# A two-layer graph kernel: a graph product moved between two output products, a norm rounded by halves, and a router split around the units

### What does this kernel compute?

```python
# layer 0
xn = layernorm(x)
x = x + (adj @ (xn @ W.T + b)) / adj.sum(-1) + (z @ W_out + b_out)     # z: linear attention of xn
h = layernorm(x)                                                       # "ln1"
idx, sc = top1(softmax(h @ Wg + bg))
x = x + sc * (relu(h @ W1[idx] + b1[idx]) @ W2[idx] + b2[idx])         # 8 experts
# layer 1
xn = layernorm(x)                                                      # "ln2"
x = x + graph(xn @ weight) + bias + attention(xn)
h = layernorm(layernorm(x)) * g + b                                    # "ln4"
logits = (h @ Wr) @ codebook.T / TEMP                                  # router, top 2 of 64 experts
x = x + moe(h, logits) + shared(h) + ffn(layernorm(moe + shared))
```

### What was edited?

In layer 0 the graph product of token tile 1 moves from ahead of both output products to between them, the transposes of ln1's tile 0 move into the second output product, and three matmuls that only kept TensorE busy are dropped. VectorE's sums and weight remainders are put in another order to match, with the expert biases' cut moved earlier and into other buffers (kf, qf in place of v). The copies of the bias rows, which were loaded in two and three pieces over cleared tiles, are laid out on the host and loaded whole. In layer 1 ScalarE rounds ln2's tile 0 in two halves; half a unit product moves ahead of a transpose of ln4; the router's remainder matmuls come behind the second unit product's `early`, and the codebook product behind that product's `after_low`.

```diff
-        b2_hi, b2_lo = v_hi[0:P, 0:D], v_lo[0:E1 + 1, 0:D]
-        cT_hi, cT_lo = v_hi[0:P, D:D + T], v_lo[0:E1 + 1, D:D + T]
+        b2_hi, b2_lo = kf_hi[:, 0:D], kf_lo[0:E1 + 1, 0:D]
+        cT_hi, cT_lo = qf_hi[:, 0:T], qf_lo[0:E1 + 1, 0:T]
...
-            sp.wait_ge(sem("cleared"), 1)
-            for a in (0, REST_ROW):
-                sp.dma_start(rows[a:a + UNIT_ROW + 1, ROW_V1, :], rows0).then_inc(sem("rows0_in"), 16)
+            sp.dma_start(rows[0:STACK, ROW_V1, :], rows0).then_inc(sem("rows0_in"), 16)
             load(2)
-            sp.wait_ge(sem("cleared"), 2)
-            for a in (0, 32, 64):
-                sp.dma_start(b2s[a:a + E0, :], b2_0).then_inc(sem("b2_0_in"), 16)
+            sp.dma_start(b2s[:, :], b2_0).then_inc(sem("b2_0_in"), 16)
...
             for tt in range(NT):
                 turn("z", tt)
-            aggregate("agg0_done", 0, 1)
...
             for tt in range(NT):
                 row_sum(bank[2 + tt], 0)
-            for tt in range(NT):
-                pe.wait_ge(sem("z_hi"), nth("z_hi", tt + 1))
-                grouped(bank[2 + tt][:, :], token_parts(v_hi, v_lo, OUT0, tt), "a", "z_lo", tt + 1, False)\
-                    .then_inc(sem("o_done"), 1)
+            mixes = [token_parts(v_hi, v_lo, OUT0, tt) for tt in range(NT)]
+            pe.wait_ge(sem("z_hi"), nth("z_hi", 1))
+            grouped(bank[2][:, :], mixes[0], "a", "z_lo", 1, False).then_inc(sem("o_done"), 1)
+            aggregate("agg0_done", 0, 1)
+            pe.wait_ge(sem("z_hi"), nth("z_hi", 2))
+            early(bank[3][:, :], mixes[1], "a", False)
+            turn("ln1", 0)
+            after_low(bank[3][:, :], mixes[1], "a", "z_lo", 2).then_inc(sem("o_done"), 1)
...
             row_sum(bank[2], 1)
-            turn("ln1", 0)
-            keep_clock(3, 0, adj_hi[:, 0, :])
             logits0(0)
...
-            pe.wait_ge(sem("ln2_hi"), nth("ln2_hi", 1))
-            early(bank[0][:, :], first, "a")
+            for h in range(2):
+                pe.wait_ge(sem("ln2_hi"), nth("ln2_hi", h + 1))
+                early(bank[0][:, :], first[2 * h:2 * h + 2], "a", h == 0)
             turn("ln2", 1)
...
             early(bank[2][:, :], units[0][0:2], "a")
-            turn("ln4", 1, True)
             pe.wait_ge(sem("ln4_hi_act"), 4)
             early(bank[2][:, :], units[0][2:4], "a", False)
+            turn("ln4", 1, True)
             after_low(bank[2][:, :], units[0], "a", "ln4_lo", 1).then_inc(sem("units0"), 1)
             pe.wait_ge(sem("ln4_hi_act"), 6)
             pe.wait_ge(sem("ln4_hi_dve"), 2)
-            router()
+            router(False)                      # hi by hi, lo by hi
             early(bank[3][:, :], units[1], "a")
+            router(True)                       # the tokens' remainder
+            after_low(bank[3][:, :], units[1], "a", "ln4_lo", 2).then_inc(sem("units0"), 1)
             pe.wait_ge(sem("codebook_in"), 16)
             pe.wait_ge(sem("rT"), 1)
...                                             # logits = rT by codebook
-            after_low(bank[3][:, :], units[1], "a", "ln4_lo", 2).then_inc(sem("units0"), 1)
...  ScalarE
+            act.wait_ge(sem("kv_done"), nth("kv_done", 1))
+            high("b2_0", b2_hi[0:96, :], b2s[0:96, :], "b2_0_in", 16)
             high_block(4)
             high_block(5)
...
                 if tt == 0:
-                    act.wait_ge(sem("o_done"), nth("o_done", 2))
-                    high("b2_0", b2_hi[0:96, :], b2s[0:96, :], "b2_0_in", 48)
                     high_block(6)
...
-            for tt in range(NT):
-                high_turned("ln2", xT_hi, tt)
+            for h in range(2):
+                high("ln2", tile_of(xT_hi, 0)[:, 2 * h:2 * h + 2, :], tile_of_bank(6)[:, 2 * h:2 * h + 2, :], "ln2_turned", 1)
+            high_turned("ln2", xT_hi, 1)
...  VectorE
-            dve.memset(rows[0:64, ROW_V1, :], 0.0).then_inc(sem("cleared"), 1)
-            dve.memset(b2s[:, :], 0.0).then_inc(sem("cleared"), 1)
...
-            for tt in range(NT):
+            def mixed0(tt):
                 dve.wait_ge(sem("agg0_done"), nth("agg0_done", tt + 1))
                 dve.scalar_tensor_tensor(out=base[:, tt, :], in0=bank[tt][:, :], scalar=degr[:, tt:tt + 1],
                                          in1=xs[:, tt, :], op0=ALU.mult, op1=ALU.add).then_inc(sem("mixed0"), 1)
-            low_block(3)
...
+            mixed0(0)
+            low_half(UP0, 0)
             for tt in range(NT):
                 dve.wait_ge(sem("o_done"), nth("o_done", tt + 1))
                 dve.wait_ge(sem("mixed0"), tt + 1)
                 dve.tensor_tensor(xs[:, tt, :], bank[2 + tt][:, :], base[:, tt, :], ALU.add).then_inc(sem("x1"), 1)
                 stats("ln1", x_tiles[tt], tt, "x1", tt + 1)
-                if tt == 1:
+                if tt == 0:
+                    mixed0(1)
+                else:
                     low_ln1(0)
                 normalize("ln1", x_tiles[tt], tt, xn_tiles[tt])
+                if tt == 0:
+                    low_half(UP0, 1)
+                    low("b2_0", b2_hi[32:64, :], b2s[32:64, :], b2_hi[32:64, :])
...
             gate_pick(0)
-            low("b2_0", b2_hi[32:64, :], b2s[32:64, :], b2_hi[32:64, :])
             low_block(4)
...
                 else:
-                    low_turned("ln2", xT_lo, xT_hi, 0)
+                    low("ln2", tile_of(xT_lo, 0), tile_of_bank(6), tile_of(xT_hi, 0), 2)
                 normalize("ln2", x_tiles[tt], tt, xn_tiles[tt])
-            low_turned("ln2", xT_lo, xT_hi, 1)
+            low("ln2", tile_of(xT_lo, 1), tile_of_bank(7), tile_of(xT_hi, 1), 3)
```

More of the change, by code:

```diff
@@ L136 @@
     "bn": LN, "mv": LN, "var": LN, "rstd": LN, "xn": NORMS,
-    "turned": NORMS, "hi": tuple(c for c in CUTS if c[0] != "ln4"), "lo": CUTS,
+    "turned": NORMS, "hi": tuple((c[0], 3) if c[0] == "ln2" else c for c in CUTS if c[0] != "ln4"), "lo": CUTS,
     "f": (("q", 1), ("k", 1), ("kv", 2), ("k1", 2), ("q1", 2), ("v1", 2)),
@@ L763, in _ @@
             first = token_parts(xT_hi, xT_lo, GNN1, 0)
-            pe.wait_ge(sem("ln2_hi"), nth("ln2_hi", 1))
-            early(bank[0][:, :], first, "a")
+            for h in range(2):
+                pe.wait_ge(sem("ln2_hi"), nth("ln2_hi", h + 1))
+                early(bank[0][:, :], first[2 * h:2 * h + 2], "a", h == 0)
             turn("ln2", 1)
             after_low(bank[0][:, :], first, "a", "ln2_lo", 1).then_inc(sem("s_done"), 1)
-            pe.wait_ge(sem("ln2_hi"), nth("ln2_hi", 2))
+            pe.wait_ge(sem("ln2_hi"), nth("ln2_hi", 3))
             pe.wait_ge(sem("x2"), 2)
@@ L859, in _, with router @@
             grouped(bank[3][:, :], token_parts(v_hi, v_lo, PROJ1, 1), "a", "y1_lo", 2).then_inc(sem("p1_done"), 1)
-            def router():
+            def router(rest):
                 parts = [(st_hi[:, ST_RF + kt * E1:ST_RF + (kt + 1) * E1], st_lo[:, ST_RF + kt * E1:ST_RF + (kt + 1) * E1],
                           xT_hi[:, kt * T:(kt + 1) * T], xT_lo[:, kt * T:(kt + 1) * T]) for kt in range(KT)]
-                grouped(bank[4][0:E1, 0:T], parts, "b", "ln4_lo", 2).then_inc(sem("r_done"), 1)
+                if rest:
+                    after_low(bank[4][0:E1, 0:T], parts, "b", "ln4_lo", 2).then_inc(sem("r_done"), 1)
+                else:
+                    early(bank[4][0:E1, 0:T], parts, "b")
             units = [token_parts(xT_hi, xT_lo, FFN1, tt) for tt in range(NT)]
@@ L1041, in _ @@
                 if j == 30:
-                    high("rows", wide_hi[0:STACK, 1024:1024 + D], rows[0:STACK, ROW_V1, :], "rows0_in", 32)
+                    high("rows", wide_hi[0:STACK, 1024:1024 + D], rows[0:STACK, ROW_V1, :], "rows0_in", 16)
                 if j == 31:
@@ L1780 @@
     cols = np.zeros((P, COLS), np.float32)
-    rows0 = np.zeros((UNIT_ROW + 1, D), np.float32)
-    rows0[0], rows0[1], rows0[UNIT_ROW] = w["L0_gnn_b"], w["L0_mix_b_out"], w["L0_ffn_b1"].reshape(E0 * DFF)
+    rows0, b2_0 = np.zeros((STACK, D), np.float32), np.zeros((96, D), np.float32)
+    for a in (0, REST_ROW):
+        rows0[a], rows0[a + 1], rows0[a + UNIT_ROW] = w["L0_gnn_b"], w["L0_mix_b_out"], w["L0_ffn_b1"].reshape(E0 * DFF)
+    for a in (0, 32, 64):
+        b2_0[a:a + E0] = w["L0_ffn_b2"]
     b1 = np.concatenate([interleaved(b[:, :, None]) for b in w["L1_ffn_b1"].reshape(-1, D // DFF, DFF)])
@@ L1799 @@
                            w["L1_ffn_bf2"]]),
-        "codebook": w["L1_ffn_codebook"].T, "b2_0": w["L0_ffn_b2"], "b2_1": w["L1_ffn_b2"],
+        "codebook": w["L1_ffn_codebook"].T, "b2_0": b2_0, "b2_1": w["L1_ffn_b2"],
         "wf2": w["L1_ffn_Wf2"],
```

### Where does the old version spend its time?

One profiled execution on the slowest core, in us unless ns is written; L12 is line 12 of the kernel. 1 busy time (PEld: TensorE's weight loads), 2 busy tenths in 40 slices (PEclk: granted clock), 3 DMA queues, 4 the chain that ended last, 5 costly groups with the idle time before them and its releaser, 6 DMA issues.

```text
span 264.6 us, 4310 instructions
## 1 busy us (share of the span) xinstructions
PE 256.6 (97%) x1571; PEld 223.7 (85%) x1571; DVE 209.6 (79%) x403; ACT 136.7 (52%) x210; POOL 17.2 (7%) x29
## 2 busy tenths in 40 slices
PE   6999999999999999999989999999999999999994
PEld 5999988887776799998878989989898898989872
DVE  7889799899899699868788899996676868684053
ACT  6478745767444347685155975434554544442031
POOL 3100000000100037000030000000000000000020
PEclk9999999999999999999999999999999999999999
DMA  5997331004434259504402645875364640000002
GB/s 123 396 395 258 135 118 43 2 0 159 160 120 140 99 192 306 179 2 159 159 0 74 246 151 206 290 308 168 152 239 156 235 159 0 0 0 0 2 0 81
DMA packets 7664, 37.12 MB, mean 140 GB/s; under 512 B 1601, under 2 KB 1857, under 8 KB 3681
## 3 DMA queue, kind: packets, MB, share of 16 engines
q1 hardware_dynamic: 7504, 36.89, 39.4%
q10 hardware_dynamic: 144, 0.03, 0.1%
HBM read 36.40 MB, written 0.52 MB: 140 GB/s over the span
## 4 chain that ended last, share of the span: by engine, by line
PE 88%; DVE 6%; DMA 2%; issue 1%; ACT 1%; SPq 0%; DVEq 0%; ACTq 0%
PE bank L429 21%; PE bank L430 20%; PE bank L431 20%; PE bank L497 6%; PE bank L447 3%; PE bank L496 3%; PE bank L436 3%; PE bank L509 3%; PE bank L438 3%; DMA raw<-stream 2%; PE bank L472 2%; DVE w_lo L1229 1%; PE bank L932 1%; PE bank L944 1%; DVE bnst L1204 1%
## 5 line engine op out<-in xcount | busy, mean ns | idle before, releaser
L1229 DVE TENSOR_TENSOR w_lo<-raw,w_hi 128x2048 fp32r<-128x2048 f32 x29 | 66.1, 2287 | 12.3 <-ACT w_hi L977 12.3
L977 ACT ACTIVATE w_hi<-raw 128x2048 fp32r<-128x2048 f32 x30 | 57.2, 1915 | 18.9 <-PE bank L431 18.9
L429 PE MATMUL bank<-xT_hi,w_hi 128*128 128x256 f32 x176 | 50.5, 287 | 0.0
L430 PE MATMUL bank<-xT_lo,w_hi 128*128 128x256 f32 x176 | 49.6, 282 | 0.0
L431 PE MATMUL bank<-xT_hi,w_lo 128*128 128x256 f32 x176 | 49.6, 282 | 0.0
L429 PEld LDWEIGHTS bank<-xT_hi,w_hi 128*128 128x128 f32 x176 | 33.6, 191 | 0.8 <-DVE w_lo L1229 0.3
L430 PEld LDWEIGHTS bank<-xT_lo,w_hi 128*128 128x128 f32 x176 | 33.6, 191 | 0.4
L431 PEld LDWEIGHTS bank<-xT_hi,w_lo 128*128 128x128 f32 x176 | 33.6, 191 | 0.0
L429 PE MATMUL bank<-w_hi,wide_hi 128*128 128x512 f32 x80 | 31.9, 398 | 0.0
L1078 ACT ACTIVATE fa<-bank,colsb 128x256 f32<-128x256 f32 x40 | 16.7, 476 | 29.2 <-PE bank L431 29.2
L431 PE MATMUL bank<-w_hi,wide_lo 128*128 128x512 f32 x80 | 31.6, 395 | 0.0
(11 more groups left out here) (340 smaller groups left out, 545.4 us busy)
## 6 DMA issues: line engine op xcount, KB each, us to landing
raw<-stream SPq DMA_DIRECT2D x31, 1024.0 KB, 4.8
raw<-stream SPq DMA_DIRECT2D x8, 256.0 KB, 6.0
xs<-x SPq DMA_DIRECT2D x2, 256.0 KB, 5.3
rows<-rows SPq DMA_DIRECT2D x1, 512.0 KB, 6.5
rows<-rows SPq DMA_DIRECT2D x1, 256.0 KB, 5.5
out<-xs SPq DMA_DIRECT2D x1, 256.0 KB, 2.0
out<-xs SPq DMA_DIRECT2D x2, 128.0 KB, 2.4
b2s<-b SPq DMA_DIRECT2D x1, 128.0 KB, 8.7
```

The lines of the kernel that those rows point to most:

```text
L429: pe.matmul(o, a_hi, b_hi, start=first, stop=False)
L430: pe.matmul(o, a_hi, b_lo, start=False, stop=False)
L977: act.activation(w_hi[i % SLOTS][:, :], raw[:, r % RAWS, :], ACT.Copy).then_inc(sem("hi_cut"), 1)
L1229: dve.tensor_tensor(w_lo[i % SLOTS][:, :], raw[:, raw_index(i) % RAWS, :], f32(w_hi[i % SLOTS][:, :]), ALU.subtract).then_inc(sem("raw_use ...
```

### How long did it take before?

| | before |
|---|---|
| time, median of 3 runs | 266.75 us (266.21 to 266.92) |
| time of the profiled execution | 266.39 us |
| its span | 264.6 us |
| TensorE busy | 256.6 us (97%) |
| VectorE busy | 209.6 us (79%) |
| ScalarE busy | 136.7 us (52%) |
| chain that ended last | TensorE 88%, VectorE 6% |

### What was expected?

TensorE was taken as busy almost throughout, with VectorE as full in the first layer's expert part. Gains of 0.1, 0.15 and 0.65 sum to 0.9: 266.75 becomes 265.9 us, range 265.1 to 266.9.

### Faster or slower?

The edit hardly moved the run time (+0.20%).

| | before | after |
|---|---|---|
| time, median of 15 runs | 266.45 us (266.17 to 266.92) | 266.89 us (266.63 to 267.73) |
| ratio of the times | | 1.0020, 95% interval 1.0012 to 1.0027 |
| time of the profiled execution | 266.39 us | 267.34 us |
| its span | 264.6 us | 265.4 us |
| TensorE busy | 256.6 us | 257.8 us |

The change makes the kernel slower, by 0.44 us. The totals of the page say little about it. It is the timeline, cut at instructions that both kernels have, that tells where the time went.

What follows compares the result with a forecast made beforehand.

Steps and rivals of the forecast that it cites:

- 0.1 in layer 0: First layer's expert part: of the 1 us freed on TensorE, 0.1 us counted as gained at the last weight remainder.
- 0.15 from the norm rounded in halves: Second layer: the product starts about 0.25 us earlier, but its next turn needs norm 1, bound by VectorE; gain 0.15.
- 0.65 around the router: Second layer: the second norm's wait (0.60) filled, ScalarE's copy (0.35) covered, that norm's turn 0.2 later; gain 0.65 us.
- its place for the second sum: First layer, VectorE: the second sum was seen to start near 69.8 in place of 68.86.
- the two remainders between norm 0 and the second sum: First layer, VectorE: half a weight remainder (1.2 us) and the expert bias's remainder (0.68) added ahead of the second sum.
- that limit: Second layer, norm by halves: the product's next turn needs norm 1, which is bound by VectorE.
- The 0.35 us ahead of the codebook product: Second layer, router: ScalarE's copy of the router result in front of the logits, to be covered by the units' rest.
- behind it the chain is TensorE's: Second layer, behind the second norm's turn: TensorE sets the chain, so the router's 0.65 us should last to the end.

### Why was the prediction wrong?

The forecast was 265.9 us, 0.85 below the 266.75 of three runs, from three gains: 0.1 in layer 0, 0.15 from the norm rounded in halves, 0.65 around the router. The kernel became 0.44 us slower. Its 266.89 us lie at the upper edge of the stated range (265.1 to 266.9), and a change within 0.3% either way had been given a chance of 0.40; the direction and the reasons were wrong.

**The main cause: a shared count in an order that the change broke.** In layer 0 the first output product was to be followed at once by VectorE's sum and the norm, while TensorE went on with the moved graph product. But both kinds of product are counted on one semaphore, and the sum waits for the count that it would have if both graph products were done. TensorE now issues one of them behind the output product, so the wait ends with that graph product, at 66.47 us in place of 65.09. VectorE stood idle for 2.05 us ahead of the sum, 1.4 of them for the graph product alone, and all of layer 0 behind it moved. With the graph products counted on a semaphore of their own, and nothing else touched, the kernel took 265.23 us beside 266.10 of the kernel before, a ratio of 0.9963 where the changed kernel has 1.0020, and layer 0 shrank from 25.32 to 23.95 us. The step that failed is the start of the first sum: the forecast has no term for it, and its place for the second sum holds only if the first begins when its product ends. The wait's number was in the kernel's text, in a table of counts that the change edits for one norm and leaves as it was for these products; the rows could not show a wait that did not yet exist.

**VectorE's order in layer 0: the delay as forecast, the end of the layer not.** The prediction said that the two remainders between norm 0 and the second sum (1.2 and 0.68 us) make that sum about 0.94 us late and the second norm 0.8, that 0.7 comes back, that VectorE then runs without a break, and that 0.1 is gained at the end of the layer. Measured from VectorE's half weight remainder at the end of the attention, which both kernels have, the second sum of the kernel with the count mended comes at 69.44 - 59.45 = 9.99 us, 0.90 later than before (68.86 - 59.77 = 9.09), and the layer's last sum 0.33 late (83.40 - 59.45 = 23.95 against 83.39 - 59.77 = 23.62). The delay is right, and the term at the end is off by 0.43 us, in two parts. By the prediction's own figures VectorE is 0.8 - 0.7 = 0.1 late where it counts 0.1 as gained: with VectorE busy without a break, time freed on TensorE can't bring that place forward. And the second norm's last step comes 1.15 us late, not 0.8 (72.32 - 59.45 = 12.87 against 71.49 - 59.77 = 11.72): on top of the sum's 0.90, VectorE waits 0.44 us there for GpSimd's power, which takes 0.95 us where it took 0.55. Timeline of the kernel before, the same norm and the layer's last sum:

```profile
70.76 0.55 POOL L379 TENSOR_TENSOR rstd<-ve,mhalf 128x1 f32<-128x1 f32 x1 [2.39 <-DVE ve L1211]
70.88 0.69 DVE L1221 TENSOR_TENSOR xT_lo<-fb,xT_hi 128x512 fp32r<-128x512 f32 x1 [0.20 <-ACT xT_hi L986]
...
71.49 0.54 DVE L1216 TENSOR_SCALAR xn<-xs,mv,rstd 128x512 f32<-128x512 f32 x1
...
83.39 0.69 DVE L1512 TENSOR_TENSOR xs<-bank,xs 128x512 f32<-128x512 f32 x1
```

**The halves of the norm: 0.15 forecast, none kept.** With layer 1's changes alone, the product starts 0.21 us earlier, and the transposes behind it stand 6.82 us after layer 0's last sum as they did before, because VectorE's norm 1 ends 6.76 us after that sum in both kernels. The prediction named that limit and still counted a part.

**The router: 0.65 forecast, 0.11 kept.** TensorE does get through the router's stretch faster: from ln4's first transposes to the first matmul of the block behind the codebook product it takes 145.18 - 135.30 = 9.88 us, where it took 144.00 - 133.39 = 10.61, and to the place where it could enter the expert loop 157.71 - 135.30 = 22.41, where it took 156.43 - 133.39 = 23.04. So 0.63 us were gained on TensorE up to the loop, the size that was forecast, but from one place and not from two. That place is the wait for the second norm: the transposes started 0.99 us after the matmul ahead of them (135.75 to 136.74) and now start 0.23 after it (138.58 to 138.81). The 0.35 us ahead of the codebook product were no wait for ScalarE's copy, as the prediction read them: that copy had ended at 140.65 + 0.38 = 141.03, the product started at 142.38, and 0.36 us of the same idle time stand in the row after.

The step that failed is "behind it the chain is TensorE's". The codebook product went behind another product's remainder matmuls, so VectorE got its logits 145.29 - 135.30 = 9.99 us after the transposes, 0.31 later than before (143.07 - 133.39 = 9.68). From the logits VectorE makes the shares that TensorE needs at the entrance of the expert loop. In the kernel before they were ready at 155.48 + 0.43 = 155.91 and TensorE came at 156.43, half a microsecond of room. With the change they are ready at 157.31 + 0.43 = 157.74, TensorE could have come at 157.71, and it starts at 158.12. Measured from the transposes, the shares come only 0.08 us earlier than before (22.44 against 22.52), TensorE 0.63. The shares are just 0.03 us too late; what fills the rest of the 0.41 is not shown (the profile puts 0.25 us down to issue). In all four kernels with the router's edits the loop starts 0.34 to 0.38 us after the shares, in the three without them it follows the matmul ahead without a gap. With the router alone put back into the changed kernel, the stretch up to the loop's first activation is 0.14 us longer, not 0.65.

**What the prediction did not weigh: the loads.** Five small transfers over cleared tiles became two whole ones. The prediction has no term for them. Put alone into the kernel before they gave 265.30 us beside 266.26, a gain of 0.96 us, larger than any of the three that were forecast, and all of it at the other end of the kernel, in the tail behind the last store (1.80 us in place of 2.91).

**The sum.** By the traces, after less before, each stretch from one instruction that both kernels have to the next: layer 0 from that half remainder to its last sum 1.70, of it 1.37 the shared count (25.32 - 23.95) and 0.33 the rest of the new order; from there to ln4's first transposes -0.15; the router, from those to the first activation of the expert loop, -0.11; the experts to the last store's issue 0.06; the tail behind it -1.06. That is 0.44 us, and 0.44 was measured. The 0.15 in the stretch to ln4 stands only in the four kernels with the changed layer 0, and the halves alone do not bring it (50.00 us with layer 1's changes alone); its cause stays open. That the kernel with the count mended ends near the forecast is chance: it gets there by the loads, not by the terms of the forecast.

### What carries over to other kernels?

Where several events share one counting semaphore, the order in which they are issued is part of every wait on it. Whoever moves an instruction has to move its place in the count, or give it a count of its own; a trace shows the slip as a wait that ends with an operation whose result nobody there reads. A gain on the busiest engine can be lost where it next meets another: here 0.63 us were gained on TensorE, VectorE's shares had 0.5 us of room at the loop, and 0.11 us were kept. That room can be read from the trace before the change. And an edit that looks like tidying, such as fewer and larger loads at the start (0.96 us here), deserves its own measurement.

### What was not expected of the hardware?

Five small loads in place of two whole ones near the start of the program lengthen the tail behind a store some 250 us later. In the four traces of kernels with whole loads the tail behind the last store's issue is 1.80 to 1.86 us, in the three with small loads 2.62 to 2.91. The last store's transfers land 1.9 us after their issue in the four and 2.4 us in the three (medians of each trace). The program behind the stores is the same. Which of the differences does it (the number of transfers, the rows of each, the memsets and waits that went with them) was not taken apart.

GpSimd's power for the second norm of layer 0, the same instruction on 128x1 values, takes 0.94 to 0.95 us in the four kernels with the changed layer 0 and 0.55 in the three others. One difference stands beside it: VectorE's remainder xT_lo, made from fb and xT_hi, starts 0.15 us ahead of the power in the kernel with the count mended (71.19 and 71.34) and 0.12 us behind it in the kernel before (70.88 and 70.76). Whether this order is the reason was not tested.

The start of the program differs by 0.7 us between executions: VectorE's half remainder starts at 59.44 to 60.13, and the whole difference is there by the first matmuls of the second group of edges (7.21 to 7.89 us; 52.22 to 52.24 us later the half remainder in all seven traces). TensorE's first long matmuls are unlike too, but their length alone does not set the start: the kernel with the loads put back has a first matmul of 0.77 us and the earliest start (59.44), and the kernel before one of 0.48 us, a wait of 0.83 us for a load behind it, and a start of 59.77. Timeline of the kernel after, TensorE's first matmul of 512 columns:

```profile
5.12 0.77 PE L493 MATMUL bank<-adj_hi 128*128 128x512 f32 x1
```

The same matmul on the timeline of the changed kernel with the graph products counted by themselves:

```profile
5.07 0.48 PE L493 MATMUL bank<-adj_hi 128*128 128x512 f32 x1
```

The granted clock reads 1.00, the level of 2.4 GHz, in that stretch of both traces, so no row here ties the longer matmul to the clock. The Trainium skill, in "TensorE: Matmul & The Clock Gate", Part 1, says that the first matmuls of a program run at half the clock and that how many do varies from run to run; the lengths of the two rows would agree with that, the column of the granted clock does not show it.
